# Which engine makes the high parts of the MLP weights, and when the second gate row is finished

## The edit

In groups 1 to 12 ScalarE also makes the high part of the W2 piece of group g+3, straight after that of the W1 piece of group g+4; VectorE makes only the low part. Both kinds of high parts count on one semaphore, so the waits for them get a new formula. The three remaining passes of the second gate row go from groups 1 to 3 to groups 9 to 11, the bias row's multiply from group 4 to 12, and GpSimd's two adds from group 5 to 13.

```diff
--- before.py
+++ after.py
@@ -50,7 +50,7 @@
 
 
 
-GA_AT = KT
+GA_AT, GB_AT = KT, 2 * KT
 HALVES = (slice(0, E // 2), slice(E // 2, E))
 OUT_PARTS = ((slice(0, E),), HALVES)
 GATE_STEPS = 4
@@ -188,7 +188,7 @@
         factor_ready, carry_ready, carry_psum, flag_ready = \
             sem("factor_ready"), sem("carry_ready"), sem("carry_psum"), sem("flag_ready")
         cols_psum, cols_ready = sem("cols_psum"), sem("cols_ready")
-        whi_ready, w2hi_ready, wlo_pool, wlo_dve = (sem(n) for n in ("whi_ready", "w2hi_ready", "wlo_pool", "wlo_dve"))
+        whi_ready, wlo_pool, wlo_dve = (sem(n) for n in ("whi_ready", "wlo_pool", "wlo_dve"))
         ohi_ready, olo_ready, wsums_step = sem("ohi_ready"), sem("olo_ready"), sem("wsums_step")
         bT_psum, cT_psum, xT_psum, zT_psum, halo_psum = (sem(f"{n}_psum") for n in ("bT", "cT", "xT", "zT", "halo"))
         bT_ready, cT_ready, xT_ready, tanh_ready, gate_ready = \
@@ -273,13 +273,12 @@
 
         def high_made(eng, m, piece):
 
-            mlp_pieces = 2 * max(m - PAIRS - 2, 0) + piece // 2
-            if on_vector_beside_mlp(m, piece):
-                eng.wait_ge(w2hi_ready, mlp_pieces + 1)
-            elif m >= PAIRS + 2:
-                eng.wait_ge(whi_ready, 4 * (PAIRS + 2) + mlp_pieces + 1)
-            else:
+            if m < PAIRS + 2:
                 eng.wait_ge(whi_ready, 4 * m + piece + 1)
+                return
+            g = 2 * (m - PAIRS) + piece // 2
+            after = g - 4 + max(g - 5, 0) + 1 if piece % 2 == 0 else min(g - 2, HG - 4) + g - 3
+            eng.wait_ge(whi_ready, 4 * (PAIRS + 2) + after)
 
         def low_made(eng, m, piece):
 
@@ -530,7 +529,7 @@
                 if m < BLOCKS:
                     split_low(m, 2 * (g % 2))
                     split_low(m, 2 * (g % 2) + 1)
-                if g == KT + 1:
+                if g == GB_AT + KT + 1:
 
                     pool.wait_ge(gb2_ready, 1)
                     for c in range(OC):
@@ -759,6 +758,8 @@
                 nc.scalar.copy(y_hi[i][:], gelu[i][:]).then_inc(ghi_ready, 1)
                 if m < BLOCKS:
                     split_high(m, 2 * (g % 2))
+                if 0 < g <= HG - 4:
+                    split_high(PAIRS + (g + 3) // 2, 2 * ((g + 3) % 2) + 1)
             place_carried(act, "act", carried)
 
         @block.vector
@@ -1135,16 +1136,10 @@
                     .then_inc(glo_ready, 1)
                 if 0 < g <= HG - 4:
 
-                    m, piece = PAIRS + (g + 3) // 2, 2 * ((g + 3) % 2) + 1
-                    part = slice(piece * E, (piece + 1) * E)
-                    raw_here(dve, m, piece)
-                    low_made(dve, m - 2, piece)
-                    block_free(dve, m, piece)
-                    nc.vector.tensor_copy(w_hi[m % 2][:, part], w_raw[m % 2][:, part]).then_inc(w2hi_ready, 1)
-                    split_low(m, piece)
-                if 0 < g < KT:
-                    gate_part(g, gate_b, None, 1)
-                if g == KT:
+                    split_low(PAIRS + (g + 3) // 2, 2 * ((g + 3) % 2) + 1)
+                if 0 < g - GB_AT < KT:
+                    gate_part(g - GB_AT, gate_b, None, 1)
+                if g == GB_AT + KT:
                     dve.wait_ge(gate_step, 2 * GATE_STEPS)
                     dve.wait_ge(b2_loaded, 16)
                     nc.vector.tensor_tensor(b2_row[:], b2_row[:], gate_b[:], ALU.mult).then_inc(gb2_ready, 1)
```

## The computation

```python
def reference(x, W_in, W_out, gamma, beta, D, proj1, proj1_bias, proj2, proj2_bias, gate_w, c, wmod):
    mod = (silu(c) @ wmod).reshape(1, 6, 1, 512)
    sa, ca, ga, sb, cb, gb = (mod[:, i] for i in range(6))
    ga = (2 * (ga >= 0) - 1) * maximum(abs(ga), 0.25)      # first gate row
    gb = (2 * (gb >= 0) - 1) * maximum(abs(gb), 0.25)      # second gate row
    h = layernorm(x) * (1 + ca) + sa                       # x: 1 x 2048 x 512
    x = x + ga * mixer(h, W_in, W_out, gamma, beta, D)     # 32 heads of 64, a decayed state, a gated norm
    h = layernorm(x) * (1 + cb) + sb
    h1 = gelu(h @ proj1.T + proj1_bias)                    # MLP: 512 -> 2048
    x = x + gb * (h1 @ proj2.T + proj2_bias)               #      2048 -> 512
    return x
```

## Where the time went without the edit

| | us |
|---|---|
| time, median of 3 runs | 298.9 (296.92 to 300.42) |
| time of the profiled execution | 299.21 |
| span of its slowest core (core 7) | 297.4 |
| spans of its 8 cores | 291.2 to 297.4 |
| PE busy | 274.5 (92%) |
| DVE (VectorE) busy | 233.0 (78%) |
| ACT (ScalarE) busy | 138.0 (46%) |
| POOL (GpSimd) busy | 171.1 (58%) |

### One profiled run, no edit

One profiled execution on the slowest core, in us unless ns is written; L12 is line 12 of the kernel. 1 busy time (PEld: TensorE's weight loads), 2 busy tenths in 40 slices (PEclk: granted clock), 3 DMA queues, 4 the chain that ended last, 5 costly groups with the idle time before them and its releaser, 6 DMA issues. The chain is left out here.

```text
span 297.4 us, 6227 instructions; the slowest of 8 cores (291.2 to 297.4 us)
## 1 busy us (share of the span) xinstructions
PE 274.5 (92%) x2089; PEld 249.5 (84%) x2089; DVE 233.0 (78%) x463; ACT 138.0 (46%) x305; POOL 171.1 (58%) x156
## 2 busy tenths in 40 slices
PE   7989994999999997999999999999998799979991
PEld 7989994998998896989888989989977698868980
DVE  5409474788989999999998989889988958997713
ACT  4404343564564454545544554555564345335430
POOL 6005374849768649387585396696696425583300
PEclk9855798899999999999999999999999779999999
DMA  7990149784685598969539737647724212557102
GB/s 165 246 326 21 20 155 332 221 228 130 118 204 148 115 320 100 160 187 66 195 108 291 213 69 191 204 113 143 179 57 136 49 25 62 140 139 149 79 1 77
DMA packets 17268, 43.73 MB, mean 147 GB/s; under 512 B 2320, under 2 KB 8528, under 8 KB 14800
## 3 DMA queue, kind: packets, MB, share of 16 engines
q1 hardware_dynamic: 17232, 43.28, 57.7%
HBM read 42.71 MB, written 0.56 MB: 145 GB/s over the span
## 5 line engine op out<-in xcount | busy, mean ns | idle before, releaser
L468 POOL TENSOR_TENSOR w_lo<-w_raw,w_hi 128x512 fp32r<-128x512 f32 x84 | 121.4, 1456 | 35.1 <-ACT w_hi L552 29.2
L1167 PE MATMUL bank<-hT_hi,w_hi 128*128 128x256 f32 x312 | 93.1, 299 | 3.9 <-ACT bT L613 3.9
L1169 PE MATMUL bank<-hT_hi,w_lo 128*128 128x256 f32 x312 | 88.9, 285 | 0.0
L1168 PE MATMUL bank<-hT_lo,w_hi 128*128 128x256 f32 x312 | 88.8, 285 | 0.0
L1167 PEld LDWEIGHTS bank<-hT_hi,w_hi 128*128 128x128 f32 x312 | 60.2, 193 | 9.1 <-ACT bT L613 4.1
L1168 PEld LDWEIGHTS bank<-hT_lo,w_hi 128*128 128x128 f32 x312 | 60.2, 193 | 0.6
L1169 PEld LDWEIGHTS bank<-hT_hi,w_lo 128*128 128x128 f32 x312 | 60.1, 193 | 0.0
L552 ACT CAST w_hi<-w_raw 128x512 fp32r<-128x512 f32 x84 | 51.2, 618 | 11.4 <-DMA w_raw<-w_blocks_dram 11.4
L484 POOL TENSOR_TENSOR c_dec<-cT,e_cum 128x256 f32<-128x256 f32 x16 | 12.5, 779 | 42.6 <-ACT cT L626 41.5
L1017 DVE TENSOR_TENSOR y_lo<-y_raw,y_hi 128x256 fp32r<-128x256 f32 x16 | 19.0, 1189 | 8.5 <-ACT y_hi L688 8.5
L1134 DVE TENSOR_TENSOR y_lo<-y_raw,y_hi 128x256 fp32r<-128x256 f32 x16 | 12.7, 792 | 11.7 <-ACT y_hi L759 11.6
(11 more groups left out here) (189 smaller groups left out, 588.3 us busy)
## 6 DMA issues: line engine op xcount, KB each, us to landing
w_raw<-w_blocks_dram SPq DMA_DIRECT2D x15, 1024.0 KB, 7.2
w_raw<-w_blocks_dram SPq DMA_DIRECT2D x16, 512.0 KB, 5.2
o_raw<-w_out_dram SPq DMA_DIRECT2D x16, 256.0 KB, 9.3
w_mod_sb<-w_mod_dram SPq DMA_DIRECT2D x4, 1024.0 KB, 12.9
cum_b<-cum_rows_scratch SPq DMA_DIRECT2D x30, 128.0 KB, 9.4
w_mod_sb<-w_mod_dram SPq DMA_DIRECT2D x8, 256.0 KB, 8.2
cum_h<-cum_rows_scratch SPq DMA_DIRECT2D x30, 64.2 KB, 10.4
w_raw<-w_blocks_dram SPq DMA_DIRECT2D x4, 256.0 KB, 10.2
```

What stands on the lines that cost most here:

```text
L468: nc.gpsimd.tensor_tensor(w_lo[m % 2][:, part], w_raw[m % 2][:, part], w_hi[m % 2][:, part].bitcast(F32), ALU.subtract).then_inc(wlo_pool, 1)
L1167: nc.tensor.matmul(bank, lhsT=hi_l, rhs=hi_r, start=start, stop=False)
L1168: nc.tensor.matmul(bank, lhsT=hi_l, rhs=lo_r, start=False, stop=False)
L1169: return nc.tensor.matmul(bank, lhsT=lo_l, rhs=hi_r, start=False, stop=stop)
```

## Measured

Faster: a run takes 1.3% less time than it did.

| | before | after |
|---|---|---|
| time, median of 4 runs each (us) | 299.66 | 295.27 |
| profiled execution (us) | 299.21 | 294.65 |
| span of its slowest core (us) | 297.4 (core 7) | 292.9 (core 1) |
| from the GELU of group 2 to that of group 15, over the 8 cores (us) | 39.68 to 39.81 | 36.66 to 36.67 |

The ratio of the times is 0.9868, 95% interval 0.9823 to 0.9914: the kernel became faster, by 0.9 to 1.8%. Executions in which one die ran more than 1% longer than the other at a lower granted clock (the longest took 320.19 us) are left out of all ratios.

What follows compares the result with a forecast made beforehand. VectorE was taken to bound the MLP groups before, TensorE from group 2 on after the change. 298.9 - 3.08 = 295.8 us, plus 0.2 for a stretched w_lo, gave 296.0 us, between 294.5 and 297.9.

Steps and rivals of the forecast that it cites:

- 3.08 us won in the MLP groups: From the GELU of group 2 to that of group 9: 22.82 us instead of 19.74; most of the loss is won.
- a free pace of 2.82 us a group: MLP groups when nothing holds TensorE: six groups, from the GELU of group 9 to that of 15, take 16.92 us.
- This term: VectorE's y_lo in group 4, counted at 1.51 us of the 3.29 us said to set the group's pace.
- a stretched w_lo here and there: VectorE's low part of the W2 piece lasting longer in some MLP groups; 0.2 us left for it.
- both casts end 2.24 us after the GELU begins: ScalarE in an MLP group: first cast starts 1.00 us after the GELU; both end after 2.24 us, below 2.82.
- The way to slower: Weight load late by 1.20 us in every group: next GELU 0.62 us late in twelve groups, 303.2 us; slower: chance 0.06.

## Afterwards

### Why the prediction was right, and where its sum was not

The forecast was 296.0 us, from 3.08 us won in the MLP groups; the kernel took 295.27 us, ratio 0.9868 (0.9823 to 0.9914). The forecast left open whether the gain is over 1%, and so does the interval. The groups ran free because VectorE's y_lo, the low part of the GELU output that TensorE waits for, no longer falls behind a GpSimd subtraction: it takes 0.42 us instead of 1.51.

- **The place and the size held.** The forecast read a free pace of 2.82 us a group and 3.08 us lost between the GELUs of groups 2 and 9. After the change every one of these groups takes 2.82 us (to 0.01) on every core, and the 13 groups from the GELU of group 2 to that of group 15 take 36.66 us instead of 39.68 to 39.81: 3.0 to 3.15 us won. Of 299.66 us, 3.1 are 1.0%, a ratio of 0.990, inside the interval. The rest of the median difference, 4.4 - 3.1 = 1.3 us, was not forecast, and its cause stays open. Between the two profiled executions the slowest core's span fell by 4.5 us: 3.08 in these groups, 0.94 because it reached the MLP earlier, 0.47 behind the last GELU. Ahead of the MLP the change touches nothing, and in profiled executions of kernels that are alike up to there the last core's first GELU began anywhere from 242.9 to 245.5 us. That the time came out within 0.7 us of the forecast is so in part luck.
- **The main cause is a collision, not the amount of work.** The forecast said that VectorE sets the pace because in a group y_lo, the W2 cast, w_lo (the low part of the W2 piece) and a pass over the second gate row make 3.29 us, y_lo alone 1.51. It noted that 1.51 us is the length beside a GpSimd subtraction, but counted it as VectorE's work. This term was mis-sized. With GpSimd's subtractions for the W1 pieces cut to 64 of 512 columns and VectorE's program untouched, the same four took 0.43 + 0.43 + 0.69 + 0.69 us, all groups ran at 2.82, and the kernel took 295.02 us (one run). VectorE's work had always fitted. Before, in groups 2 to 5, y_lo began 0.15 to 0.49 us after a GpSimd subtraction had begun and ended 0.3 us behind it; TensorE's weight load waited 0.5 us for it, and as the lag came back each group, so did the wait. After the change y_lo begins 0.56 us ahead of the subtraction.
- **The parts do not add up.** Moving the casts alone brought the 13 groups to 36.66 us, all that the whole change wins in them; moving the gate row and GpSimd's adds alone to 37.1; moving the adds alone to 38.06. From 39.77 us, the mean of the cores before, that is 3.1, 2.7 and 1.7: the first two make far more than the whole. Each is enough, or nearly, to get y_lo ahead of GpSimd. A price for each part by the length that it had on VectorE, worked out ahead of these runs, gave 38.6 us for the casts alone and 38.0 for the gate row alone.
- **The 3.08 us had two sources.** The forecast put them all on VectorE's load. Four groups lost 0.32 to 0.39 us each; 1.71 us were lost in one group, behind GpSimd's two adds (2.90 us) with two splits at their heels. Putting the adds eight groups later took this one away and left the four.
- **The stretched w_lo.** The forecast set 0.2 us aside for "a stretched w_lo here and there". It is stretched in most groups (median 1.31 us of the 12, 0.69 by itself) and costs these groups nothing: they keep 2.82 us, as its block is needed three groups later.
- **ScalarE had the room.** Forecast: both casts end 2.24 us after the GELU begins; measured 2.08, with 0.73 us idle before the next GELU. The way to slower, a weight piece that lands late in every group and holds up the GELU behind the casts, did not come about: the GELUs kept 2.82 us.

The Trainium skill's page "SBUF — State Buffer", section "Who interferes with whom", says that a VectorE instruction with two inputs in SBUF contends with a GpSimd instruction that reads SBUF, and that whichever comes second is held up until the first is done. The trace agrees: y_lo (two SBUF inputs) took 0.42 us when it began 0.56 us ahead of the subtraction, after the change, and 1.51 us when it began 0.49 us into it, before.

Open: moving the casts alone measured 0.9958 (0.9912 to 1.0004), the whole change 0.9868, though the 13 groups agree to 0.02 us; moving the gate row and GpSimd's adds alone measured 0.9850 (0.9759 to 0.9941), though its groups take 0.4 us longer. The last core began its first GELU at 243.16 (casts alone) and 243.02 us in the profiled executions. A part of the gap lies in the metric, the slowest of 8 cores. The mean span of the 8 cores, in the executions that count, was 294.2 us before (over 9), 290.9 after the whole change (4), 291.5 with the casts alone (8) and 291.3 with the gate row and adds alone (3), while executions of one kernel lay up to 3.0 us apart. By this measure the three changes win 3.3, 2.7 and 2.9 us, near what they win in the groups. With the casts alone the slowest core was 3.9 us above the mean of the 8, with the whole change 2.7; what sets these apart was not found.

### What to carry to other kernels

Before adding up an engine's lengths, compare each with the shortest of the same form in the trace: an operation at three times its shortest length may be waiting inside, as y_lo was here, and that part of the sum can go when its start moves. Where VectorE feeds TensorE beside a busy GpSimd, see to it that the short operation on the path begins ahead of the GpSimd instruction, and let an operation that is needed late be the one that collides. And several cures for one lag need not add: try each alone before paying for all.

### What was not expected of the hardware

Where GpSimd's instructions follow each other without a gap (259.10 to 266.74 us before), VectorE got about one operation in at each of their ends: y_lo, cast, w_lo and y_lo took 1.51, 1.51, 1.61 and 1.49 us in turn, about as long as the GpSimd instruction that each met (1.67 us, then 1.45, 1.45 and 1.58, the means of the merged lines), though alone they take 0.41 to 0.69. The collision lengthens both sides: GpSimd's own subtraction took 1.66 to 1.71 us in groups 3 to 5, where a gate pass or, in group 5, the bias row's multiply was running on VectorE as it began, and 1.29 us after the change. How far this by itself kept the lag up, no run separates.
